# Exponentials in a ring of twelve equal chunks, and the four diagonal key blocks weighted in one burst

## The edit

PT becomes a ring of twelve chunks of 512 columns, and each unit takes the next chunk whatever its width (so heads of 256 or 128 columns stand side by side in one). Key blocks 0 to 3 of the first half are one burst and so are blocks 4 to 7 of the second; blocks 0 and 1, and 2 and 3, of the second half remain bursts of two. An exponential waits until the key block that held its chunk a round earlier has been weighted. The banks left free become 2 for "max" and 1 for "st", from 3 and 2.

```diff
@@ -31,8 +31,8 @@
 SCALE = (1.0 / np.sqrt(DH), 1.0 / np.sqrt(T))
 BANK = 512
 NW = 2 * 2 * KC
-BANKS, PT_SLOTS = 7, 3
-LEFT_FREE = {"max": 3, "st": 2}
+BANKS, RING = 7, 12
+LEFT_FREE = {"max": 2, "st": 1}
 PLANS = 4
 LAG = 120.0
 LANES = 4
@@ -74,6 +74,15 @@
 PV_LAST = [max(u for u, e in enumerate(EXPU) if e[:2] == hk) for hk in PVS]
 PV_FIRST = [min(u for u, e in enumerate(EXPU) if e[:2] == hk) for hk in PVS]
 HALF_END = (3, NPV - 1)
+BURSTS = [(0, 1, 2, 3), (4, 5), (6, 7), (8, 9, 10, 11)]
+BURST_OF = {v: b for b in BURSTS for v in b}
+UNIT_OF = {(PVS.index((half, kb)), j + i): (u, i * w) for u, (half, kb, j, n, w) in enumerate(EXPU) for i in range(n)}
+
+
+def chunk_user(o):
+
+    turn, u = divmod(o - RING, NEX)
+    return turn, PVS.index(EXPU[u][:2])
 BROUGHT = (("q", "k", "v", "r", "u"), ("q", "k", "v", "f"))
 
 
@@ -289,27 +298,27 @@
                 free += [("pe", ("st", o // NEX // NG, o // NEX % NG, o % NEX)) for o in last_u]
                 job("pe", ("st", k, g, u), mm(n * w, 1) + 60 * n * (kb >= 4 * half), due, [("sp", ("send", k, g))] + free
                     + ([("act", ("ones", (g + 1) * GH - 1))] if k == 0 and u == 0 else []), PE_LAG)
-                v = PVS.index((half, kb))
                 free = []
-                if u == PV_FIRST[v]:
-                    o = (k * NG + g) * NPV + v - PT_SLOTS
-                    free = [("pe", ("pv", o // NPV // NG, o // NPV % NG, o % NPV | 1))] if o >= 0 else []
+                if ordinal >= RING:
+                    o, v = chunk_user(ordinal)
+                    free = [("pe", ("pv", o // NG, o % NG, BURST_OF[v][-1]))]
                 free += [("act", ("exp", o // NEX // NG, o // NEX % NG, o % NEX)) for o in last_u]
                 job("act", ("exp", k, g, u), ac(n * w), due, [("pe", ("st", k, g, u))] + free)
 
-            for v in range(1, NPV, 2):
+            for i, burst in enumerate(BURSTS):
+                v = burst[-1]
                 half, kb = PVS[v]
                 due = gs + tg * PV_LAST[v] / NEX - 500
-                cost = 250 + sum(4 * (BANK - max(j - 4 * half, 0) * P) / 2.4 for j in (kb - 1, kb))
+                cost = 250 + sum(4 * (BANK - max(j - 4 * half, 0) * P) / 2.4 for j in (PVS[b][1] for b in burst))
                 free = []
-                if kb == 1 and m + half >= 1:
+                if PVS[burst[0]][1] == 0 and m + half >= 1:
                     o = m + half - 1
                     free = [("act", ("ocopy", o // 2 // NG, o // 2 % NG, o % 2))]
-                if k or g or v > 1:
-                    o = (k * NG + g) * NPV + v - 2
-                    free.append(("pe", ("pv", o // NPV // NG, o // NPV % NG, o % NPV)))
+                if k or g or i:
+                    o = k * NG + g - (i == 0)
+                    free.append(("pe", ("pv", o // NG, o % NG, BURSTS[i - 1][-1])))
                 job("pe", ("pv", k, g, v), cost, due, [("act", ("exp", k, g, PV_LAST[v]))] + free
-                    + ([(emptier(("v", k)), ("v", k, i)) for i in range(4)] if g == 0 and v == 1 else []), PE_LAG)
+                    + ([(emptier(("v", k)), ("v", k, i)) for i in range(4)] if g == 0 and i == 0 else []), PE_LAG)
             for t in range(2):
                 due = gs + tg * PV_LAST[HALF_END[t]] / NEX
                 o = m + t - 1
@@ -487,14 +496,14 @@
         QS = sb("QS", [P, HEADS * T], BF16)
         KS = sb("KS", [P, HEADS * T], BF16)
         parts = sb("parts", [P, 3, 2, T], BF16)
-        PT = sb("PT", [P, PT_SLOTS, GH, BANK])
+        PT = sb("PT", [P, RING, BANK])
         x = sb("x", [P, 2, NT, D])
         xn = sb("xn", [P, 2, D])
         X = sb("X", [P, 2, KC, T], F32R)
 
         def unit_slot(k, c):
 
-            return PT[:, 0, c, :] if k == 0 and c < NW // 2 else proj[:, c % 2, :]
+            return PT[:, c, :] if k == 0 and c < NW // 2 else proj[:, c % 2, :]
 
         rope_b = sb("rope_b", [P, BANK])
         proj = sb("proj", [P, 2, BANK])
@@ -939,14 +948,13 @@
 
             def exponentials(k, g, u):
                 half, kb, j, n, wd = EXPU[u]
-                v = PVS.index((half, kb))
                 s = (k * NG + g) * NEX + u
                 act.wait_ge(*st_full.upto(0, s + 1))
-                q = (k * NG + g) * NPV + v
-                if u == PV_FIRST[v] and q >= PT_SLOTS:
-                    act.wait_ge(*pv_done.upto(0, q - PT_SLOTS + 1))
+                if s >= RING and (s == RING or chunk_user(s) != chunk_user(s - 1)):
+                    turn, v = chunk_user(s)
+                    act.wait_ge(*pv_done.upto(0, turn * NPV + v + 1))
                 src = bank_of(("st", k, g, u))[:, 0:n * wd].rearrange("p (h q) -> p h q", h=n)
-                act.activation(PT[:, q % PT_SLOTS, j:j + n, 0:wd], src, ACT.Exp,
+                act.activation(PT[:, s % RING, 0:n * wd].rearrange("p (h q) -> p h q", h=n), src, ACT.Exp,
                                scale=float(SCALE[STAGES[k][1]])).then_inc(exp_done.sem, 1)
 
             def outputs_copied(k, g, t):
@@ -1391,21 +1399,21 @@
             def weighted_values(k, g, last):
                 half = PVS[last][0]
                 pe.wait_ge(*exp_done.upto(k, g * NEX + PV_LAST[last] + 1))
-                if PVS[last][1] == 1:
+                if PVS[BURST_OF[last][0]][1] == 0:
                     if k or g or half:
                         pe.wait_ge(*o_copied.upto(k, 2 * g + half))
                     else:
                         pe.wait_ge(o_zero, 1)
-                if g == 0 and last == 1:
+                if g == 0 and BURST_OF[last] == BURSTS[0]:
                     pe.wait_ge(*empty(("v", k, 3)))
-                for v in (last - 1, last):
+                for v in BURST_OF[last]:
                     kb = PVS[v][1]
-                    slot = ((k * NG + g) * NPV + v) % PT_SLOTS
                     cols = BANK - max(kb - 4 * half, 0) * P
                     for j in range(GH):
                         h = g * GH + j
+                        u, at = UNIT_OF[v, j]
                         mm = pe.matmul(O[32 * j:32 * j + VA, BANK - cols:BANK], Vaug[:, kb, h * VA:(h + 1) * VA],
-                                       PT[:, slot, j, 0:cols], start=(kb == 0), stop=(kb == 4 * half + 3), tile_position=(0, 32 * j))
+                                       PT[:, ((k * NG + g) * NEX + u) % RING, at:at + cols], start=(kb == 0), stop=(kb == 4 * half + 3), tile_position=(0, 32 * j))
                     mm.then_inc(pv_done.sem, 1)
 
             def turn_outputs(k, g, t):
```

## The program it belongs to

```python
def _L0_attn_ref(x, Wq, bq, Wk, bk, Wv, bv, Wo, bo):
    ...
    scores = jnp.einsum('bhqd,bhkd->bhqk', Q, K) / scale
    causal = jnp.tril(jnp.ones((S, S), dtype=bool))
    scores = jnp.where(causal, scores, jnp.float32(-jnp.inf))
    attn = jax.nn.softmax(scores, axis=-1)
    out = jnp.einsum('bhqk,bhkd->bhqd', attn, V)
    out = out.transpose(0, 2, 1, 3).reshape(B, S, H)
    return out @ Wo.T + bo
...
xn = _layernorm(x, axis=-1)
x = x + _L0_attn_ref(xn, ...) + _L0_ffn_ref(xn, ...)
xn = _layernorm(x, axis=-1)
x = x + _L1_attn_ref(xn, ...) + _L1_ffn_ref(xn, ...)
```

## Baseline

| | us |
|---|---|
| time, median of 3 (lowest, highest) | 1407.84 (1406.69, 1410.6) |
| the profiled execution: its time / its span | 1408.6 / 1406.9 |
| VectorE busy | 1124.1 (80%) |
| GpSimd busy | 366.2 (26%) |
| weighting matmuls (L1407), busy | 286.0 |
| exponentials (L949), busy | 616.7 |

### One profiled run, no edit

How to read it: one execution, slowest core, us unless ns; L and a number is a source line. 1 busy time by engine, 2 the same in 40 slices (tenths; PEclk the granted TensorE clock), 3 DMA queues, 4 the chain that set the end, 5 groups by cost and what they waited for, 6 DMA issues and landing times.

```text
span 1406.9 us, 27070 instructions
## 1 busy us (share of the span) xinstructions
PE 1342.9 (95%) x9758; PEld 781.8 (56%) x9758; DVE 1124.1 (80%) x3530; ACT 904.5 (64%) x1761; POOL 366.2 (26%) x329
## 2 busy tenths in 40 slices
PE   3799999989999999999999999999999999999997
PEld 2666555556446555655655655656644655555443
DVE  7898887888887898679978779588897878976851
ACT  2726767555775867577566585765677587656764
POOL 4633425022021403046350054502202140301000
PEclk9699999999999999999999999999999999999999
DMA  7440030220304021330301404004040402121000
GB/s 235 89 91 1 2 91 18 46 68 2 92 2 99 2 66 42 78 98 1 91 2 41 119 1 92 17 1 106 3 91 3 99 2 58 35 64 45 17 2 30
DMA packets 47364, 71.82 MB, mean 51 GB/s; under 512 B 7904, under 2 KB 19968, under 8 KB 47232
## 3 DMA queue, kind: packets, MB, share of 16 engines
q1 hardware_dynamic: 47232, 70.10, 20.1%
HBM read 14.51 MB, written 6.59 MB: 15 GB/s over the span
## 4 chain that ended last, share of the span: by engine, by line
PE 82%; DVE 12%; ACT 3%; issue 2%; DMA 1%; ACTq 0%; DVEq 0%
PE WB L1257 22%; PE O L1407 18%; PE WB L1364 18%; PE WB L1385 15%; PE WB L1388 4%; ACT PT L949 2%; DVE WB L1193 2%; PE WB L1415 2%; DVE mxa L1198 1%; PE WB L1284 1%; PE WB L1423 1%; DVE suffix L1123 1%; PE WB L1328 1%; DVE xn L1065 1%; DMA QS<-nmT 1%
## 5 line engine op out<-in xcount | busy, mean ns | idle before, releaser
L949 ACT ACTIVATE PT<-WB 128x512 f32<-128x512 f32 (+1 forms) x1216 | 616.7, 593 | 246.9 <-PE WB L1388 165.0
L1193 DVE CUSTOM_DVE_ANT_0 WB<-WB,negmask 128x128 f32<-128x128 f32 (+3 forms) x1024 | 472.9, 520 | 84.0 <-PE WB L1364 82.5
L1385 PE MATMUL WB<-QS,KS 99*128 99x512 bf16 (+3 forms) x1536 | 404.8, 330 | 13.4 <-ACT PT L949 2.9
L1364 PE MATMUL WB<-KS,QS 96*128 96x512 bf16 (+3 forms) x1536 | 356.2, 328 | 7.8 <-DVE mxa L1193 3.4
L1198 DVE TENSOR_REDUCE mxa<-WB 128x1 f32<-128x512 f32 x512 | 327.2, 683 | 41.8 <-PE WB L1364 40.5
L1407 PE MATMUL O<-PT,Vaug 128*17 128x512 f32 (+3 forms) x3072 | 286.0, 490 | 1.2 <-ACT PT L949 0.8
L1385 PEld LDWEIGHTS WB<-QS,KS 99*128 99x128 bf16 x1536 | 147.1, 98 | 145.6 <-ACT PT L949 42.0
L1364 PEld LDWEIGHTS WB<-KS,QS 96*128 96x128 bf16 x1536 | 123.7, 98 | 174.5 <-issue 49.6
L1388 PE MATMUL WB<-ident,negmask 128*128 128x128 bf16 x1024 | 197.2, 224 | 0.0
L1407 PEld LDWEIGHTS O<-PT,Vaug 128*17 128x17 f32 x3072 | 70.7, 97 | 152.3 <-issue 105.5
L798 POOL TENSOR_TENSOR proj<-proj,parts 128x512 f32<-128x512 f32 x60 | 69.9, 1169 | 216.3 <-ACT parts L915 216.3
(11 more groups left out here) (160 smaller groups left out, 1517.5 us busy)
## 6 DMA issues: line engine op xcount, KB each, us to landing
QS<-parts SPq DMA_DIRECT2D x96, 256.0 KB, 4.5
KS<-parts SPq DMA_DIRECT2D x96, 256.0 KB, 4.7
x<-in_x SPq DMA_DIRECT2D x4, 1024.0 KB, 5.6
out<-x SPq DMA_DIRECT2D x8, 512.0 KB, 3.2
W_q<-raw_q SPq DMA_DIRECT2D x4, 256.0 KB, 2.6
W_k<-raw_k SPq DMA_DIRECT2D x4, 256.0 KB, 2.9
w_o<-in_w_o SPq DMA_DIRECT2D x4, 256.0 KB, 2.8
W_v<-raw_v SPq DMA_DIRECT2D x4, 256.0 KB, 3.6
```

Source lines behind the costliest of these rows:

```text
L949: act.activation(PT[:, q % PT_SLOTS, j:j + n, 0:wd], src, ACT.Exp, scale=float(SCALE[STAGES[k][1]])).then_inc(exp_done.sem, 1)
L1193: ins = dve.tensor_tensor_reduce(s, s, negmask[:, BANK - wd:BANK], 1.0, -BIG, ALU.add, ALU.max, dst)
L1364: mm = pe.matmul(bank[:, q * wd:(q + 1) * wd], QS[0:KR, h + qb * P:h + (qb + 1) * P], KS[0:KR, h + seg * BANK:h + seg * BANK + wd], start= ...
L1385: mm = pe.matmul(bank[:, i * wd:(i + 1) * wd], KS[0:KM, h + kb * P:h + (kb + 1) * P], QS[0:KM, h + q0:h + q0 + wd], start=True, stop=not cut)
```

## A guess before measuring

The prediction took TensorE to bound the kernel: 1407.8 us, less 16 us for 64 fewer bursts, plus 2 us for ScalarE's new waits, gives 1394 us, range 1381 to 1410.

## Timing with the edit

New time over old: 1.0082, so slower.

The changed kernel takes 1423.3 us (median of 5, 1416.1 to 1426.2) against 1409.9 us before (5 runs, 1406.7 to 1410.6): a ratio of 1.0082, 95% interval 1.0059 to 1.0105, so 0.8% slower. The profiled executions differ by 14.7 us (1421.6 against 1406.9 us).

What follows compares the result with a forecast made beforehand.

Steps and rivals of the forecast that it cites:

- 2 us for the ring's new waits: ScalarE runs one unit ahead of the eleven-chunk joined burst, not two; most new waits hidden by TensorE work, 2 us charged.
- TensorE sets the end: TensorE, busy 95% of the span against ScalarE's 64%, bounds the time; work it no longer issues saves nearly one for one.
- A burst change costs 0.25 us, so 16 us are saved: On TensorE, entering a burst costs 0.11 us and leaving 0.14 us; 64 fewer bursts save 16 us.
- The path to slower: Joined burst waits for its last exponential, ScalarE restarts from an empty ring: 32 us cost, 1424 us; slower given 0.17.
- Small waits move both ways by replanning: The static order of all engines is replanned, moving small waits both ways; no size given.

## Review

### Why the prediction was wrong

It forecast 1394 us, faster, from 64 burst changes saved at 0.25 us each less 2 us for waits; 1423.3 us was measured, 13.4 us above the kernel before.

**The main cause: the lower reserve of PSUM banks, which the forecast gave no term at all. This step failed.** The change also lowers the banks kept free, from 3 and 2 to 2 for max units (scores from which VectorE takes row maxima) and 1 for score units (scores that ScalarE turns into exponentials). With that constant changed alone, the kernel before went from 1409.2 to 1434.6 us: 25.4 us slower. Ring and joined bursts on top of it take 11.3 us off, to 1423.3 us. The trace of the changed kernel fits this. Beside the kernel with the lower reserve alone, its gaps at the ends of bursts are 14.0 us shorter (44.3 to 30.3), and its other gaps between matmuls are the same (137.1 and 136.9 us; 116.0 before). Waits over 25 ns ahead of max units are 27.1 us in it, 24.1 us with the lower reserve alone and 11.6 us before; those ahead of score units are 27.5, 35.3 and 26.5 us. How the reserve makes these waits, step by step, was not followed.

**2 us for the ring's new waits: this term failed too, where the reserve is the old one.** It was taken from ScalarE's slack (over 500 us idle) and from a comparison with the burst of key blocks 0 and 1, behind which two units fit before. The burst that matters is the last of a half: behind it the third slot took four units of the next key block, and the ring of twelve takes one. With the old reserve put back, ring and joined bursts add 21.1 us (1409.2 to 1430.3) where the forecast has 14 us saved. The ring alone accounts for 2.5 us of it and the joining for 18.7 us. In that kernel scores for the next half stay in their banks behind the burst: the second unit past the end of the first half waits 2.8 us for its exponential (0.3 us before), and a score unit holds its bank for 1.79 us (1.60 before). With sixteen chunks in place of twelve, and the same reserve, it took 1398.7 us, 31 us less, and the unit's wait was 0.3 us. In the changed kernel itself this wait is missing: it is 0.1 us there, and a score unit holds its bank for 1.43 us. Idle time of ScalarE costs nothing by itself; a bank that it leaves full stops TensorE, whose work stands in a fixed order. "Perfetto Trace Analysis" of the Trainium skill, § Optimization Strategy, says that consistent bubbles on an engine that should be saturated can mean too little SBUF or PSUM for the next tile; the runs agree, since four more chunks took 31 us off.

**The two costs do not add.** At the old reserve the twelve chunks are too few for the joined burst, at the lower one the reserve costs; either way the joined kernel stays above the kernel before. Counted in the other order the change is ring +2.5, joining +18.7, lower reserve -7.0 us, with the same sum of 14.2 us over the 1409.2 us of the kernel before in those runs. Four bursts, sixteen chunks and the old reserve together took 1398.7 us, against 1410.3 us for the kernel before in that round.

**TensorE sets the end: right.** It is busy for 95% of the span in both kernels, and what it waits for is what the time moves by.

**A burst change costs 0.25 us, so 16 us are saved: right in size.** In the changed kernel the joined burst of 1280 columns leaves 0.15 us on leaving, like the short ones, and all gaps at burst ends together fell from 47.4 to 30.3 us.

**The path to slower was named, with 0.5 us for each of 64 bursts and 1424 us: close to the time, and by luck.** It had the burst itself waiting for its last exponential. In the changed kernel the waits ahead of bursts, beyond the constant 0.10 us of each, come to 0.2 us. Other units wait, for banks, and part of the price is the clock.

**Small waits move both ways by replanning: right, and small.** Moving 1594 steps of TensorE's order by one constant changed the time by 0.05%, with an interval of 0.3%.

What stays open: why joining with sixteen chunks brings only 2 us, when its gaps at burst ends are 11 us shorter (46.6 to 35.9 us). The clock has a part in it. The granted clock was 0.978 to 0.980 in all four runs with four bursts and 0.982 to 0.990 in all six with six bursts, so it is not the chance of one execution; in the two traces the stretches at the low clock hold 9.7 us more (37.8 to 47.5 us), all of it in the first 100 us. What causes that is not known. The reserve of 2 and 1 was not tried with sixteen chunks, nor the ring of twelve with six bursts at that reserve.

### What to carry to other kernels

Give every line of a change a term in the sum, the tuning constants too: the one that got none here cost the most. A reserve tuned with a change is part of that change; by itself it moved the time by +25 us in one order and by -7 us in the other, so measure each part both alone and taken out of the whole.

Before joining bursts, count how many units the producer can run past the last burst of a phase and not past the first one; a buffer that a burst fills to eleven twelfths is no longer a buffer. The slack of the engine in between is not what to price: ask which scarce resource (here one of seven PSUM banks) its waiting work holds, and who stands in order behind it.

### What the runs showed of the hardware

Of the 31.9 us that the changed kernel lost against its saving, 20.9 us lie in gaps at the full clock and 11.0 us in stretches that touch 1.2 GHz, slow columns and waits together; the forecast had not counted these at all. The clock of the kernel before is not full throughout after start-up either: from 100 us on, TensorE was at 1.2 GHz for 14.7 us before and for 34.1 us in the changed kernel. One trace says little on this by itself, since two kernels with the same order of steps (four bursts, twelve chunks, the old reserve, with and without shared constant tiles) had 38.8 and 52.4 us. Over all runs the mean granted clock was 0.982 before (35 runs) and 0.977 in the changed kernel (5 runs).

After a wait of 2.71 us for a bank, a burst took 3.62 us, where the same burst takes 1.91 us at the full clock. "TensorE: Matmul & The Clock Gate" of the Trainium skill, in its section on psum-queue depth-cycling, tells of a kernel that cycles through PSUM banks, and whose short idle times between groups of matmuls bring the clock down again and again. The runs agree in kind: the kernel with joined bursts, twelve chunks and the old reserve, whose waits ahead of score units are 32.9 us, was granted 0.970 to 0.976; with sixteen chunks these waits are 28.1 us and the clock was 0.978 to 0.980.
